# A graph network on one core: the first attention edge stage takes in the search for each node's last edge, with longer lags and more buffers

**Profiler page.** One profiled execution on the slowest core, in us unless ns is written; L12 is line 12 of the kernel. 1 busy time (PEld: TensorE's weight loads), 2 busy tenths in 40 slices (PEclk: granted clock), 3 DMA queues, 4 the chain that ended last, 5 costly groups with the idle time before them and its releaser, 6 DMA issues. The chain is left out here.

```text
span 11404.3 us, 81326 instructions
## 1 busy us (share of the span) xinstructions
PE 4465.4 (39%) x15877; PEld 3003.7 (26%) x15877; DVE 6589.5 (58%) x11020; ACT 1415.8 (12%) x3304; POOL 8115.1 (71%) x8559
## 2 busy tenths in 40 slices
PE   3167666663222222243232323332323234444443
PEld 3066656662111111121111111111111123333332
DVE  9966666666555555555555555555555555555555
ACT  3011111111000000010000000000000023333333
POOL 2177777776777777757777776777777777777776
PEclk8555555555555555565555555555555555555665
DMA  3177788774333333323333333333333323333332
GB/s 96 57 200 206 205 203 205 205 204 124 98 99 98 99 99 98 91 71 98 100 98 99 98 100 80 98 99 99 98 99 98 95 60 81 82 82 81 81 83 68
DMA packets 1061469, 1264.91 MB, mean 111 GB/s; under 512 B 489075, under 2 KB 841315, under 8 KB 1060611
## 3 DMA queue, kind: packets, MB, share of 16 engines
q0 software_dynamic: 303968, 521.40, 20.5%
q1 hardware_dynamic: 638571, 636.33, 17.4%
q10 hardware_dynamic: 118432, 101.99, 3.6%
HBM read 830.35 MB, written 428.44 MB: 110 GB/s over the span
## 5 line engine op out<-in xcount | busy, mean ns | idle before, releaser
L825 POOL DMA_INDIRECT e_got<-kv_tab,dst_cols x1664 | 1584.1, 952 | 518.1 <-issue 507.3
L1106 POOL DMA_INDIRECT e2a_got<-x_tab,src_cols x1616 | 1524.8, 944 | 566.6 <-issue 566.6
L1763 POOL DMA_INDIRECT e_got<-h_tab,src_tcols x1616 | 1532.4, 948 | 502.5 <-issue 502.5
L1106 POOL DMA_INDIRECT e2b_got<-x_tab,src_cols x1616 | 1524.8, 944 | 512.0 <-issue 512.0
L1106 POOL DMA_INDIRECT e_got<-x_tab,src_cols x1616 | 1524.7, 944 | 507.3 <-issue 507.3
L835 PE MATMUL e_Q<-e_window,e_pick 128*128 128x96 f32 x3328 | 797.3, 418 | 696.9 <-issue 442.5
L1122 PE MATMUL e_EA<-we_We,e_attr 128*128 128x384 f32 x808 | 577.4, 870 | 1072.3 <-DVE e_emsg L1141 1072.3
L1122 PE MATMUL e2a_EA<-we_W_edge,e2a_attr 128*128 128x384 f32 x808 | 579.9, 873 | 1056.5 <-DVE e2a_emsg L1141 1056.5
L1122 PE MATMUL e2b_EA<-we_W_edge,e2b_attr 128*128 128x384 f32 x808 | 581.0, 874 | 1051.7 <-DVE e2b_emsg L1141 1051.7
L835 PEld LDWEIGHTS e_Q<-e_window,e_pick 128*128 128x128 f32 x3328 | 713.9, 317 | 803.2 <-issue 600.2
L1141 DVE TENSOR_TENSOR e2b_emsg<-e2b_EA,e2b_got 128x768 f32<-128x768 f32 x202 | 192.9, 955 | 728.4 <-issue 711.5
(11 more groups left out here) (368 smaller groups left out, 10371.3 us busy)
## 6 DMA issues: line engine op xcount, KB each, us to landing
scan_out<-e_out SPq DMA_DIRECT2D x416, 200.0 KB
e_window<-q_tab SPq DMA_DIRECT2D x1664, 48.0 KB
scan_out<-e_out SPq DMA_DIRECT2D x404, 196.0 KB
scan_out<-e_out SPq DMA_DIRECT2D x202, 384.0 KB
scan_out<-e2a_out SPq DMA_DIRECT2D x202, 384.0 KB
scan_out<-e2b_out SPq DMA_DIRECT2D x202, 384.0 KB
e_rel<-rel_row ACTq DMA_DIRECT2D x416, 128.0 KB
e_keep<-keep_row ACTq DMA_DIRECT2D x416, 100.0 KB
```

Source lines behind the costliest of these rows:

```text
L825: e.indirect_dma_start(got[u][:, k, :], None, kv_tab, bass.IndirectOffsetOnAxis(dst_c[:, c * K + k:c * K + k + 1], axis=0)).then_inc(s_g[u ...
L1106: e.indirect_dma_start(got[s % RS][:, k, :], None, x_tab, bass.IndirectOffsetOnAxis(src_cols[:, q:q + 1], axis=0)).then_inc(edge_got[s % R ...
L1763: e.indirect_dma_start(got[c % RG][:, k, :], None, h_tab, bass.IndirectOffsetOnAxis(src_tcols[:, q:q + 1], axis=0)).then_inc(s_g[c % RG], 16)
```

**Old kernel.**

| what | value |
|---|---|
| time before, median of 3 runs | 11399.82 us (11399.76 to 11401.9) |
| profiled execution, its own time | 11406.15 us |
| profiled execution, span | 11404.3 us |
| GpSimd (POOL) busy | 8115.1 us, 71% of the span |
| VectorE (DVE) busy | 6589.5 us, 58% |
| TensorE (PE) busy | 4465.4 us, 39% |
| ScalarE (ACT) busy | 1415.8 us, 12% |
| gathers of e0 on GpSimd (L825) | 1664, 1584.1 us busy, first and last start 578.3 and 2673.3 us |

**Computes.**

```python
q = (embeds[rows] @ qW).reshape(e, HEADS, dh)
k = (embeds[cols] @ kW).reshape(e, HEADS, dh)
v = (embeds[cols] @ vW).reshape(e, HEADS, dh)
scores = jnp.clip(jnp.einsum('ehd,ehd->eh', q, k), -10.0, 10.0)
exp_s = jnp.exp(scores)
norms = jax.ops.segment_sum(exp_s, rows, num_segments=nvar)[rows]
w = exp_s / (norms + 1e-08)
res = jax.ops.segment_sum(w[:, :, None] * v, rows, num_segments=nvar).reshape(nvar, d)
return embeds + res
...
x = _layernorm(x + _L0_gnn_ref(x, L0_gnn_qW, L0_gnn_kW, L0_gnn_vW, src, dst), axis=-1)
```

**Modification.** The stage find0 is gone as a stage of its own. Its work is spread over the chunks of e0: ScalarE counts the row starts with a Sign activation and an accumulator at chunks 8 to 56, GpSimd issues the 49 gathers of rows between its own gathers, one every second chunk from chunk 80 on, and ScalarE counts in the rows four chunks later. VectorE makes the masks at chunk 6 and the positions once all counts are there. Within e0 the queries of a chunk are picked three chunks ahead instead of two, the scan and the turning back run three chunks behind instead of one, and the gathered rows have six buffers instead of four. The broadcast rows of two chunks are loaded by one transfer, and the store of a chunk is issued 13 chunks behind instead of 4. In the preparation, the node numbers keep an added 0.5, which the Sign counts need.

```diff
--- before.py
+++ after.py
...
-                    e.tensor_scalar(node_q[:, :], node_q[:, :], -0.5, None, ALU.add).then_inc(p_tail, 1)
-                    e.wait_ge(p_tail, 9)
+                    e.wait_ge(p_tail, 8)
                     e.tensor_copy(start_idx[:, :], tmp[:, :]).then_inc(p_tail, 1)
...
-        with Phase("find0", group="node") as ph:
...
-        with Phase("e0", group="edge") as ph:
+        with Phase("e0", group="edge") as ph, Phase("find0", group="node") as pf:
+            QL, SL, RG0 = 3, 3, RG
...
-            pick = [ph.sb(f"pick{s}", [P, K, P]) for s in range(2)]
-            rel = [ph.sb(f"rel{u}", [P, CH], BF16) for u in range(U)]
-            KR = 6
-            keep = [ph.sb(f"keep{i}", [PAY, CH], BF16) for i in range(KR)]
+            pick = [ph.sb(f"pick{i}", [P, K, P]) for i in range(4)]
+            rel = [ph.sb(f"rel{i}", [P, 2 * CH], BF16) for i in range(4)]
...
-            got = [ph.sb(f"got{u}", [P, K, 2 * D]) for u in range(U)]
+            got = [ph.sb(f"got{i}", [P, K, 2 * D]) for i in range(RG0)]
...
-            pay = [ph.sb(f"pay{s}", [P, K, PAY]) for s in range(2)]
+            pay = [ph.sb(f"pay{i}", [P, K, PAY]) for i in range(4)]
...
-            Q = [ph.ps(f"Q{s}", [P, CH]) for s in range(2)]
+            Q = [ph.ps(f"Q{s}", [P, CH]) for s in range(3)]
...
+            B = [ph.ps(f"B{s}", [P, CH]) for s in range(2)]
...
+            ROWS_AT, GOT_AT, KEEP_AT = 8, 80, 6
+            COUNT_AT = GOT_AT + 4
+            END_AT = COUNT_AT + 2 * NT + 4
...
+                    BEHIND = 13
...
+                        if c >= BEHIND:
+                            store(c - BEHIND)
...
                 def _(e):
                     for c in range(NCH0):
-                        u = c % U
-                        after(e, v_pay, c - U + 1)
+                        i = c % RG0
+                        after(e, v_pay, c - RG0 + 1)
                         for k in range(K):
-                            e.indirect_dma_start(got[u][:, k, :], None, kv_tab,
-                                                 bass.IndirectOffsetOnAxis(dst_c[:, c * K + k:c * K + k + 1], axis=0)).then_inc(s_g[u], 16)
+                            e.indirect_dma_start(got[i][:, k, :], None, kv_tab,
+                                                 bass.IndirectOffsetOnAxis(dst_c[:, c * K + k:c * K + k + 1], axis=0)).then_inc(s_g[i], 16)
+                        if GOT_AT <= c < GOT_AT + 2 * NT and (c - GOT_AT) % 2 == 0:
+                            q = (c - GOT_AT) // 2
+                            e.wait_ge(a_row, q // G + 1)
+                            after(e, a_cnt, q - G + 1)
+                            e.indirect_dma_start(found[:, q % G, :], None, src_lin.rearrange("(r c) -> r c", c=CH),
+                                                 bass.IndirectOffsetOnAxis(row_i[:, q:q + 1], axis=0)).then_inc(row_got[q % G], 16)
 
                 @block.tensor
                 def _(e):
                     def queries(c):
                         e.wait_ge(v_pick, c + 1)
                         e.wait_ge(s_w[c % U], 16 * K * (c // U + 1))
-                        after(e, v_prod, c - 1)
                         for k in range(K):
-                            ins = e.matmul(Q[c % 2][:, k * D:(k + 1) * D], pick[c % 2][:, k, :], window[c % U][:, k, :], start=True, stop=True)
+                            ins = e.matmul(Q[c % 3][:, k * D:(k + 1) * D], pick[c % 4][:, k, :], window[c % U][:, k, :], start=True, stop=True)
                         ins.then_inc(t_q, 1)
...
-                    queries(0)
-                    queries(1)
+                    for c in range(QL):
+                        queries(c)
+                    e.wait_ge(a_first, 1)
+                    e.matmul(M[2][:, 0:NCH0], ones_f[:, :], first_f[:, :], start=True, stop=True).then_inc(t_first, 1)
+                    e.wait_ge(a_first, 2)
                     for c in range(NCH0):
                         e.wait_ge(v_pay, c + 1)
                         e.wait_ge(a_den, c + 1)
                         after(e, v_scan, c - 2)
                         for k in range(K):
-                            ins = e.transpose(M[c % 3][0:PAY, k * P:(k + 1) * P], pay[c % 2][:, k, :], ident[:, :])
+                            ins = e.transpose(M[c % 3][0:PAY, k * P:(k + 1) * P], pay[c % 4][:, k, :], ident[:, :])
                         ins.then_inc(t_fwd, 1)
-                        if c > 0:
-                            turn_back(c - 1)
-                        if c + 2 < NCH0:
-                            queries(c + 2)
-                    turn_back(NCH0 - 1)
+                        if c + QL < NCH0:
+                            queries(c + QL)
+                        if c >= SL:
+                            turn_back(c - SL)
+                    for c in range(NCH0 - SL, NCH0):
+                        turn_back(c)
...
+                    def masks():
...
-                        if c + 2 < NCH0:
-                            picks(c + 2)
-                        if c > 0:
-                            scan(c - 1)
+                        if c + 4 < NCH0:
+                            picks(c + 4)
+                        if c >= SL:
+                            scan(c - SL)
+                        if c == KEEP_AT:
+                            masks()
+                        if c == END_AT:
+                            ends()
                         e.wait_ge(a_exp, c + 1)
-                        e.tensor_tensor(pay[s][:, :, 0:D].rearrange("p k (h d) -> p k h d", h=HEADS),
-                                        got[c % U][:, :, D:2 * D].rearrange("p k (h d) -> p k h d", h=HEADS),
-                                        weight(s).unsqueeze(3).to_broadcast([P, K, HEADS, DH]), ALU.mult).then_inc(v_pay, 1)
-                    scan(NCH0 - 1)
+                        after(e, t_fwd, c - 3)
+                        e.tensor_tensor(pay[c % 4][:, :, 0:D].rearrange("p k (h d) -> p k h d", h=HEADS),
+                                        got[c % RG0][:, :, D:2 * D].rearrange("p k (h d) -> p k h d", h=HEADS),
+                                        weight(c).unsqueeze(3).to_broadcast([P, K, HEADS, DH]), ALU.mult).then_inc(v_pay, 1)
+                    for c in range(NCH0 - SL, NCH0):
+                        scan(c)
...
+                    def rows_of(q):
+                        after(e, a_le, q)
+                        e.activation(junk[:, 0:NCH0], firsts[:, :], ACT.Sign, bias=node_q[:, q:q + 1], scale=-1.0,
+                                     accum_out=above[:, q:q + 1]).then_inc(a_le, 1)
+                        if q % G == G - 1:
+                            e.wait_ge(a_le, q + 1)
+                            at = slice(q - G + 1, q + 1)
+                            e.activation(row_f[:, at], above[:, at], ACT.Relu, bias=half_col[:, 0:1], scale=0.5)
+                            e.activation(row_i[:, at], above[:, at], ACT.Relu, bias=half_col[:, 0:1], scale=0.5).then_inc(a_row, 1)
+
+                    def count(q):
+                        e.wait_ge(row_got[q % G], 16 * (NG + q // G + 1))
+                        if q > 0:
+                            e.wait_ge(a_cnt, q)
+                        else:
+                            e.wait_ge(a_le, NT)
+                        e.activation(junk[:, :], found[:, q % G, :], ACT.Sign, bias=node_q[:, q:q + 1], scale=-1.0,
+                                     accum_out=in_row[:, q:q + 1]).then_inc(a_cnt, 1)
...
+                        if c >= SL + 2:
+                            to_out(c - SL - 2)
+                        if c % 2 == 0 and c + 8 < NCH0:
+                            rel_in((c + 8) // 2)
+                        if c % 2 == 0 and c + 4 < NCH0:
+                            keep_in((c + 4) // 2)
+                        if ROWS_AT <= c < ROWS_AT + NT:
+                            rows_of(c - ROWS_AT)
+                        if COUNT_AT <= c < COUNT_AT + 2 * NT and (c - COUNT_AT) % 2 == 0:
+                            count((c - COUNT_AT) // 2)
```

More of the change, by code:

```diff
@@ L434, in _ @@
                     e.tensor_tensor(tmp[:, :], tmp[:, :], before[:, :], ALU.add).then_inc(p_tail, 1)
-                    e.tensor_scalar(node_q[:, :], node_q[:, :], -0.5, None, ALU.add).then_inc(p_tail, 1)
-                    e.wait_ge(p_tail, 9)
+                    e.wait_ge(p_tail, 8)
                     e.tensor_copy(start_idx[:, :], tmp[:, :]).then_inc(p_tail, 1)
                     e.tensor_tensor(row_f[:, :], row_f[:, :], flag[:, :], ALU.mult).then_inc(p_tail, 1)
+                    e.wait_ge(p_tail, 10)
+                    e.tensor_scalar(row_f[:, :], row_f[:, :], float(EP), None, ALU.add).then_inc(p_tail, 1)
                     e.wait_ge(p_tail, 11)
-                    e.tensor_scalar(row_f[:, :], row_f[:, :], float(EP), None, ALU.add).then_inc(p_tail, 1)
+                    e.tensor_copy(end_idx[:, 0:NT], row_f[:, :]).then_inc(p_tail, 1)
                     e.wait_ge(p_tail, 12)
```

(150 more changed lines are left out.)

**Effect.** Run time stayed within half a per cent, down by 0.15%.

The changed kernel takes 11383.79 us (median of 20 runs, 11377.95 to 11395.13), the kernel before 11401.0 us (median of 20 runs, 11394.22 to 11411.03). The ratio is 0.9985, with a 95% interval of 0.9978 to 0.9992: 17 us less, 0.15%. The profiled execution of the changed kernel took 11395.13 us, the slowest of its runs, so its total isn't compared; its stages are.

A forecast was written before the change was run, and what follows sets the result against it. GpSimd's unbroken queue of gathers was taken to set e0. Terms: -91.6 (find0 gone) + 61.6 (its 49 gathers) - 9 (waiting) + 1.5 (tail) = about -37 us, taken as -36: 11364 us, range 11350 to 11384.

The forecast's parts named there:

- the chain through TensorE, VectorE and ScalarE keeps up: In e0 the 1664 gathers on GpSimd make the stage; longer lags and two more buffers give back at most 10.8 us.
- the two large terms: Before and in e0: removing find0 takes 91.6 us away; its 49 gathers in GpSimd's queue put 61.6 us back.
- The other stream that might have become the limit: In e0, DMA engines or SyncE stretch chunks from 5.03 to 5.2 us: 71 us added, about 11435 us; slower at 0.06.
- the counts on ScalarE: In e0, ScalarE, busy for 82 of 500 us in mid-stage, takes the counts; they should cost nothing.
- the outcome that had been given 0.10: Whole kernel: time within 0.2% of the kernel before, chance 0.10.
- The price of a gather: On GpSimd in e0, a gather takes 0.952 us plus about 0.305 us of issue, together 1.257 us.
- The 10.8 us of waiting for the payload: On GpSimd in e0, time waiting for a buffer to come free; the sum takes 9 us of it off.
- 1.5 us more was forecast for the scan three chunks behind: End of e0: the scan three chunks behind leaves perhaps 1.5 us more after the last gather.

**Why the prediction was right, and where its gain went.**

**The main cause.** The stage is as long as GpSimd's queue of gathers, before and after. The change takes a stage of 89 us off the path and puts its 49 gathers, 62.4 us, into that very queue. With these 49 gathers left out, the changed kernel took 11328.6 us instead of 11383.8. What remained of the difference, 26 us, was what the move could give, and 13.2 us of it were lost again because the other 1664 gathers became longer; the next stage starts 23.1 us earlier, with 10.0 us from less idle time and a shorter end.

**Right: lags and buffers give nothing.** The forecast said that the chain through TensorE, VectorE and ScalarE keeps up, so that longer lags could give back at most the waiting. The lags and buffers alone made the kernel no faster: ratio 1.0006 (0.9997 to 1.0015), although the next stage started 5.0 us earlier in the profiled execution. The search moved inside with the old lags gave 11377.4 us (ratio 0.9977, 0.9968 to 0.9986), at least as good as the whole change (0.9985, 0.9978 to 0.9992). The two intervals overlap, so the times don't tell these two apart; in the traces the next stage starts 8.8 us earlier with the old lags, 2665.9 against 2674.7 us.

**Right: the direction and the two large terms.** The forecast took 91.6 us off for the stage that is gone and put 61.6 us back for its 49 gathers; measured were 88.7 and 62.4. The first gather came 4.3 us after the preparation's last VectorE instruction, not 2.4, and the preparation itself ended 0.9 us later. The other stream that might have become the limit, the DMA engines or SyncE, did not: the counts on ScalarE and the extra transfers left GpSimd waiting for nothing.

**Wrong: the size, half of what was forecast.** The forecast was -36 us, with a chance of 0.84 on more than 0.2%; the median moved by -17 us, 0.15%, which is the outcome that had been given 0.10. It lies inside the range of 11350 to 11384 us by 0.2 us, less than the 1.6 us by which the kernel before differed between two series; that it lies inside is luck. Two terms were mis-sized, the first by far the larger:

- The price of a gather was taken as fixed at 0.952 us. It rose to 0.960 us, 13.2 us over the stage. It is no constant: a gather that overlaps no pick (the VectorE instruction that builds the one-hot matrix for a chunk's queries) takes 0.948 us in both kernels, one that overlaps a pick took on average 0.970 us before (469 of them) and 0.991 after (440). That is (0.970 - 0.948) x 469 = 10 us before and (0.991 - 0.948) x 440 = 19 us after. One single gather of 3.68 us adds 2.7: it stands beside VectorE's two instructions for the masks, which the change moved into this stage and the sum left out. With the picks written in a slower form that doesn't hold up GpSimd, the changed kernel took 11367.3 us instead of 11383.8 and the mean gather 0.947 us. Why an overlap costs more in the new order wasn't tried, but the traces show where the time goes: a pick that begins 0.1 to 0.3 us before a gather is the costliest, since the gather then ended 0.81 to 0.82 us after the pick's end. Such meetings were 47 before and 71 after, and they cost 6 us before and 13 after.
- The 10.8 us of waiting for the payload were booked as recoverable, with 9 of them coming back. Idle time fell by 4.9 us. The waits of that row, before and after, in us in total, number and longest:

```profile
POOL e_got L825 <- DVE e_pay L899: 10.8, 19, 1.6
```

```profile
POOL e_got L762 <- DVE e_pay L868: 12.2, 40, 0.3
```

  About half of the 10.8 us, 19 x 0.30, was the ordinary gap after every gather, put down to whoever signalled last; only the other half was waiting. After the change the row is longer, but it is 40 gaps of 0.30 us each, so nothing was waited for at all.

The tail went the other way: 1.5 us more was forecast for the scan three chunks behind, and the time from the last gather to the next stage fell from 24.4 to 19.3 us. The longer lag isn't needed for that, since with the search moved and the old lags it was 19.7 us. In the kernel before, TensorE was still picking queries 11.6 us after the last gather had started, in the changed kernel it had begun the last of them 6.4 us ahead of it; that this shortened the tail is likely, but not tried.

**Open.** These terms give -23 us for the stage, the medians -17 us. In the profiled executions, the time behind the stage, with unchanged work, was 8706.6 us before and 8718.6 after (11404.3 - 2697.7 and 11393.3 - 2674.7). These 12 us lie in the gathers of the four later edge stages, which were busy 1.8 to 1.9 us longer in each of three and 6.5 us longer in the last. So this execution's gathers were a little longer everywhere, by 1.2 ns or more, which makes some 2 of the 13.2 us above as well. With the search moved under the old lags, and with the 49 gathers left out, the time behind the stage was 8705.6 and 8706.0 us, so neither the search nor the lags need bring it about; what part of it the median of the changed kernel holds stays open.

**What to carry to other kernels.**

Where one queue is busy without a gap, work moved into its stage is paid for in that queue: price the instructions that land there first, then the time of the removed stage, and expect little from longer lags on the other engines. A wait that is made of many pieces of the ordinary gap is no wait: divide it by its count. And the price of a queue's instruction is only constant while its neighbours' timing is; look which instruction the longest ones overlap, and try that one in another form.

**What the runs showed of the hardware.**

A VectorE instruction and a gather issued from GpSimd can slow each other down. In this stage two kinds of instruction did it. One is the pick, a `tensor_scalar` from bf16 to f32 in SBUF, 128 x 512 in 0.48 us: every gather over 1.02 us but one overlapped a pick. The gather waits for the pick's end, but only if the pick is running at certain moments of it: with a pick that began 0.1 to 0.3 us before, the gather ended 0.81 to 0.82 us after the pick's end (118 gathers in the two traces), while a pick that began in the gather's first 0.2 us left it at about 0.95 us. The other is the pair that writes the masks, which held the one remaining gather up:

```profile
530.00 3.68 POOL L762 DMA_INDIRECT e_got<-kv_tab,dst_cols  x1 [0.30 <-issue]
...
531.05 1.81 DVE L826 TENSOR_TENSOR find_keep_b<-find_dst_i,find_prev_i 128x1616 bf16<-128x1616 int32 x1
532.89 0.58 DVE L828 TENSOR_SCALAR find_neg_b<-find_keep_b 128x1616 bf16<-128x1616 bf16 x1
```

In all six traces one gather beside the masks took 2.5 to 3.8 us and ended 0.20 to 0.21 us after the second of them (where the search was still a stage of its own, it was a gather of the search); which of the two held it wasn't tried. The scan, the products and the reductions alone left a gather at 0.948 us. The pick in the form with an accumulator took 0.745 us for the same output and left the gathers at 0.947 us; the slower instruction made the kernel 16.5 us faster, by the medians. The picks pay too: they took up to 0.72 us beside gathers, 0.748 us at most in the accumulator's form, where the shortest was 0.732.
